# Gathered edge rows in rings of eight buffers, gathered four groups ahead

**Profile.** How to read it: one execution, slowest core, us unless ns; L and a number is a source line. 1 busy time by engine, 2 the same in 40 slices (tenths; PEclk the granted TensorE clock), 3 DMA queues, 4 the chain that set the end, 5 groups by cost and what they waited for, 6 DMA issues and landing times.

```text
span 792.8 us, 15433 instructions
## 1 busy us (share of the span) xinstructions
PE 760.4 (96%) x4340; PEld 551.9 (70%) x4340; DVE 679.9 (86%) x2585; ACT 662.5 (84%) x1483; POOL 572.1 (72%) x599
## 2 busy tenths in 40 slices
PE   2899999999999999999999999999999999999992
PEld 1577777677767777776777776777677677767771
DVE  6889899889889988988998998898899889889951
ACT  4778888888988888898888888898888888988880
POOL 6767777777777777777777777777777777777432
PEclk9999999999999999999999999999999999999997
DMA  6547666665666676666566666657666665765521
GB/s 188 191 165 243 221 188 227 228 212 193 238 232 194 236 235 206 205 231 232 193 246 236 198 220 235 225 191 246 235 197 232 235 216 198 238 237 194 180 102 55
DMA packets 75262, 166.00 MB, mean 209 GB/s; under 512 B 39405, under 2 KB 46853, under 8 KB 62765
## 3 DMA queue, kind: packets, MB, share of 16 engines
q1 hardware_dynamic: 54924, 128.53, 46.4%
q0 software_dynamic: 18816, 36.12, 14.6%
q10 hardware_dynamic: 1440, 0.40, 0.3%
HBM read 90.59 MB, written 76.86 MB: 211 GB/s over the span
## 4 chain that ended last, share of the span: by engine, by line
PE 94%; DVE 2%; ACT 1%; DMA 1%; issue 1%; POOL 0%; ACTq 0%; POOLq 0%; DVEq 0%
PE bO L960 22%; PE bP L947 22%; PE bT L938 17%; PE bE L960 5%; PE bP L997 5%; PE bM L1016 5%; PE bP L1000 5%; PE bM L1014 5%; PE bO L954 3%; PE bM L938 1%; PE bE L954 1%; PE bM L1012 1%; DMA b<-in_L_gnn_msg_b_dram 1%; DVE st L699 1%; POOL out_dram L506 0%
## 5 line engine op out<-in xcount | busy, mean ns | idle before, releaser
L506 POOL DMA_INDIRECT out_dram<-xd,row_idx x192 | 191.4, 997 | 82.5 <-issue 58.8
L501 POOL DMA_INDIRECT xs<-in_x_dram,in_idx x188 | 182.5, 970 | 57.3 <-issue 57.0
L501 POOL DMA_INDIRECT xd<-in_x_dram,in_idx x188 | 177.6, 945 | 57.3 <-issue 52.4
L960 PEld LDWEIGHTS bO<-U,uT 128*128 128x128 f32 x1568 | 195.2, 192 | 31.1 <-issue 23.7
L960 PE MATMUL bO<-U,uT 128*128 128x128 f32 x1568 | 209.1, 276 | 0.0
L947 PE MATMUL bP<-hT,U1a 128*128 128x512 f32 x392 | 205.2, 605 | 2.6 <-ACT hT L556 2.6
L619 ACT ACTIVATE uT<-bP,c 128x512 f32<-128x512 f32 x196 | 133.8, 683 | 54.9 <-PE bP L947 54.9
L852 DVE TENSOR_TENSOR xin<-bO,xin 128x512 f32<-128x512 f32 x196 | 134.2, 685 | 33.6 <-PE bO L960 33.6
L561 ACT ACTIVATE y<-xin,shift,rstd 128x128 f32<-128x128 f32 x344 | 159.9, 494 | 0.0
L699 DVE BATCH_NORM_STATS2 st<-xin 128x6 f32<-128x128 f32 x784 | 155.9, 276 | 2.6 <-DMA xin<-in_x_dram 2.6
L769 DVE TENSOR_SCALAR y<-xin,mean,rstd 128x128 f32<-128x128 f32 x440 | 128.9, 360 | 5.1
(11 more groups left out here) (109 smaller groups left out, 922.4 us busy)
## 6 DMA issues: line engine op xcount, KB each, us to landing
xin<-in_x_dram SPq DMA_DIRECT2D x49, 1024.0 KB
out_dram<-xin SPq DMA_DIRECT2D x48, 1024.0 KB, 4.3
erow_dram<-xd SPq DMA_DIRECT2D x48, 256.0 KB
ea<-in_edge_attr_dram SPq DMA_DIRECT2D x49, 128.0 KB
mask<-mask_dram SPq DMA_DIRECT2D x49, 128.0 KB, 3.2
out_dram<-xd,row_idx POOLq DMA_INDIRECT x192
xs<-in_x_dram,in_idx POOLq DMA_INDIRECT x188
xd<-in_x_dram,in_idx POOLq DMA_INDIRECT x188
```

The costliest lines, as they stand in the source:

```text
L501: pool.indirect_dma_start(t[:, c, :], None, x, bass.IndirectOffsetOnAxis(in_idx[:, g, n, c:c + 1], 0)).then_inc(s_src[g % R], 16)
L506: pool.indirect_dma_start(out, bass.IndirectOffsetOnAxis(table[:, g, c:c + 1], 0), xd[g % R][:, c, :], None, bounds_check=NODES - 1, oob_i ...
L960: last = mm(bank[:, c * D:(c + 1) * D], u[:, c, :], U2[:, :], start=False, stop=c == 3, skip_group_check=seeded)
```

**Old kernel.**

| What | Number |
|---|---|
| Time, median of 3 runs | 795.09 us |
| Time of the profiled execution | 794.61 us |
| Span of its trace | 792.8 us, granted clock 0.99 |
| VectorE, ScalarE, GpSimd busy | 679.9, 662.5, 572.1 us |
| GpSimd: gathers L501, 376 indirect DMAs | 360.1 us busy |
| GpSimd: scatters L506, 192 indirect DMAs of row_idx | 191.4 us busy |
| GpSimd's waits for a plain store ahead of a scatter | 30.7 us in 5 waits, longest 10.4 us |
| VectorE's waits ahead of the scan L876, for TensorE | 24.5 us in 48 waits |
| DMA queue of the gathers and scatters, share of 16 engines | 14.6% |

**Reference program.**

```python
h = jnp.maximum(_layernorm(x, axis=-1), 0.0)
# the layer, applied to h:
row, col = (edge_index[0], edge_index[1])
m_in = jnp.concatenate([h[row], edge_attr], axis=1)
z = jax.nn.relu(m_in @ msg_w1 + msg_b1)
messages = z @ msg_w2 + msg_b2
aggregated = jax.ops.segment_sum(messages, col, num_segments=h.shape[0])
u = jax.nn.relu(jnp.concatenate([h, aggregated], axis=1) @ upd_w1 + upd_b1)
out = x + u @ upd_w2 + upd_b2
```

**Patch.** The rings of `xs` and `xd` get eight buffers in place of four (`RE`), and GpSimd gathers group g+4 in place of g+2 ahead of the scatter of group g-1. Groups 2 and 3 are gathered before its loop. The semaphores of the gathers, scatters and copies of `xd` go by the ring of eight, and SyncE's loop has eight steps in its body in place of four. The rings of `xin` stay at four.

```diff
+    RE, EDGE_AHEAD = 8, 4
...
-        xs = [sb(f"xs{s}", [P, C, D]) for s in range(R)]
-        xd = [sb(f"xd{s}", [P, C, D]) for s in range(R)]
+        xs = [sb(f"xs{s}", [P, C, D]) for s in range(RE)]
+        xd = [sb(f"xd{s}", [P, C, D]) for s in range(RE)]
...
+            for k in range(RE):
+                step(0, k)
+            with sp.Fori(1, LAST // RE - 1) as i:
+                for k in range(RE):
+                    step(i, k)
+            for k in range(RE):
+                step(LAST // RE - 1, k)
+            last_step()
...
+            for n in range(AHEAD, EDGE_AHEAD):
+                gather(0, xs[n], n)
+                gather(1, xd[n], n)
             for g in range(G):
-                n, old = g + AHEAD, g + AHEAD - R
+                n, old = g + EDGE_AHEAD, g + EDGE_AHEAD - RE
                 if n < G:
                     if old >= 0:
                         pool.wait_ge(s_ye, 2 * old + 1)
-                    gather(0, xs[n % R], n)
+                    gather(0, xs[n % RE], n)
                     if old >= 0:
-                        pool.wait_ge(s_scat[n % R], 16 * C * (old // R + 1))
-                        pool.wait_ge(s_keep[n % R], 16 * (old // R + 1))
-                    gather(1, xd[n % R], n)
+                        pool.wait_ge(s_scat[n % RE], 16 * C * (old // RE + 1))
+                        pool.wait_ge(s_keep[n % RE], 16 * (old // RE + 1))
+                    gather(1, xd[n % RE], n)
...
-                    dve.wait_ge(s_src[nxt], landed(g + 1))
-                    stats(nxt, range(T, NT)).then_inc(s_tiles_stats, 1)
+                    dve.wait_ge(s_src[(g + 1) % RE], landed(g + 1))
+                    stats(g + 1, range(T, NT)).then_inc(s_tiles_stats, 1)
```

More of the change, by code:

```diff
@@ L58, in bass_preln_gnn @@
     AHEAD = 2
+    RE, EDGE_AHEAD = 8, 4
     assert 2 * DE == P and C == 4 and T == 16 and 8 < TV < 12
-    assert G == -(-EDGES // GE) and LAST % R == 0
+    assert G == -(-EDGES // GE) and LAST % RE == 0 and RE % R == 0
     NODE_LAST = NODES - GN
@@ L176, in bass_preln_gnn @@
         s_mask = [sem(f"s_mask{s}") for s in range(2)]
-        s_src = [sem(f"s_src{s}") for s in range(R)]
+        s_src = [sem(f"s_src{s}") for s in range(RE)]
         s_store = [sem(f"s_store{s}") for s in range(R)]
-        s_keep = [sem(f"s_keep{s}") for s in range(R)]
-        s_scat = [sem(f"s_scat{s}") for s in range(R)]
+        s_keep = [sem(f"s_keep{s}") for s in range(RE)]
+        s_scat = [sem(f"s_scat{s}") for s in range(RE)]
         s_late, s_back = sem("s_late"), sem("s_back")
@@ L230, in wait, with filled @@
                 eng.wait_ge(s, count)
-        def filled(i, k, slots):
-            return (R // slots) * i + k // slots + 1
+        def filled(i, k, slots, period=R):
+            return (period // slots) * i + k // slots + 1
         def landed(g):
-            return 2 * C * 16 * (g // R + 1) - (C * 16 if g % R == 0 else 0)
+            return 2 * C * 16 * (g // RE + 1) - (C * 16 if g % RE == 0 else 0)
         def node_rows(t, base):
@@ L345, in step @@
             def step(i, k):
-                g = R * i + k
+                g = RE * i + k
                 static = isinstance(g, int)
                 if not static or g > 0:
-                    keep_rows(g - 1, (k - 1) % R)
+                    keep_rows(g - 1, (k - 1) % RE)
                 if not static or g + 3 <= LAST:
                     if not static or g > 0:
-                        sp.wait_ge(s_store[(k - 1) % R], 16 * filled(i, k - 1, R))
+                        sp.wait_ge(s_store[(k - 1) % R], 16 * filled(i, k - 1, R, RE))
                     load_x(NODE_LAST if static and g + 3 == LAST else (g + 3) * GN, (k + 3) % R)
@@ L365, in last_step @@
                 last_before = (LAST - 1) % R
-                keep_rows(LAST - 1, last_before)
+                keep_rows(LAST - 1, (LAST - 1) % RE)
                 sp.wait_ge(s_store[last_before], 16 * filled(0, LAST - 1, R))
@@ L371, in last_step @@
                                  xin[k][:, 4 * q:4 * q + 4, :]).then_inc(s_store[k], 16)
-            for k in range(R):
[L374 to L382, removed]
+            for k in range(RE):
[6 more added lines that the diff above has]
+            last_step()
+            for k in range(RE):
+                sp.wait_ge(s_keep[k], 16 * (LAST // RE))
+            for k in range(R):
                 sp.wait_ge(s_store[k], 16 * (LAST // R + Q * (k == 0)))
@@ L501, in gather @@
                     pool.indirect_dma_start(t[:, c, :], None, x,
-                                            bass.IndirectOffsetOnAxis(in_idx[:, g, n, c:c + 1], 0)).then_inc(s_src[g % R], 16)
+                                            bass.IndirectOffsetOnAxis(in_idx[:, g, n, c:c + 1], 0)).then_inc(s_src[g % RE], 16)
             def scatter(g, table):
                 for c in range(C):
-                    pool.indirect_dma_start(out, bass.IndirectOffsetOnAxis(table[:, g, c:c + 1], 0), xd[g % R][:, c, :], None,
-                                            bounds_check=NODES - 1, oob_is_err=False).then_inc(s_scat[g % R], 16)
+                    pool.indirect_dma_start(out, bass.IndirectOffsetOnAxis(table[:, g, c:c + 1], 0), xd[g % RE][:, c, :], None,
+                                            bounds_check=NODES - 1, oob_is_err=False).then_inc(s_scat[g % RE], 16)
             pool.wait_ge(s_in_idx, 2)
+            for n in range(AHEAD, EDGE_AHEAD):
+                gather(0, xs[n], n)
+                gather(1, xd[n], n)
             for g in range(G):
-                n, old = g + AHEAD, g + AHEAD - R
+                n, old = g + EDGE_AHEAD, g + EDGE_AHEAD - RE
                 if n < G:
@@ L528, in _ @@
                     scatter(g - 1, row_idx)
-            for k in range(R):
-                pool.wait_ge(s_scat[k], 16 * C * (LAST // R))
+            for k in range(RE):
+                pool.wait_ge(s_scat[k], 16 * C * (LAST // RE))
             with pool.If(late != 0):
                 pool.wait_ge(s_store[LAST % R], 16 * (LAST // R + Q))
-                for k in range(R):
-                    pool.wait_ge(s_keep[k], 16 * (LAST // R))
+                for k in range(RE):
+                    pool.wait_ge(s_keep[k], 16 * (LAST // RE))
                 with pool.Fori(0, LAST) as g:
@@ L549, in _ @@
             scatter(LAST, out_idx)
-            pool.wait_ge(s_scat[LAST % R], 16 * C * (LAST // R + 1))
+            pool.wait_ge(s_scat[LAST % RE], 16 * C * (LAST // RE + 1))
         @block.scalar
@@ L568, in norm_tiles, with norm_edges @@
                         last.then_inc(s_y3, 1)
-            def norm_edges(s, r, js):
+            def norm_edges(g, js):
+                s = g % 2
                 for j in js:
-                    t, tile, k = (xs[r], ys, j) if j < C else (xd[r], yd, j - C)
+                    t, tile, k = (xs[g % RE], ys, j) if j < C else (xd[g % RE], yd, j - C)
                     last = nc.scalar.activation(tile[s][:, k, :], t[:, k, :], ACT.Identity,
@@ L610, in _ @@
             act.wait_ge(s_ln, LN)
-            norm_edges(0, 0, range(C))
+            norm_edges(0, range(C))
             act.wait_ge(p_hT, 1)
@@ L637, in group @@
                     act.wait_ge(s_ln, 2 * LN)
-                    norm_edges(0, 0, range(C, NE))
-                norm_edges(s, k % R, range(NE, 2 * C))
+                    norm_edges(0, range(C, NE))
+                norm_edges(g, range(NE, 2 * C))
                 norm_tiles(s, k % R, range(T - 4, T - 3))
@@ L670, in group @@
                     act.wait_ge(s_ln, LN * (g + 3))
-                    norm_edges(1 - s, (k + 1) % R, range(0, C))
+                    norm_edges(g + 1, range(0, C))
                 evac_u(g, 3)
                 if more:
-                    norm_edges(1 - s, (k + 1) % R, range(C, NE))
+                    norm_edges(g + 1, range(C, NE))
                     act.wait_ge(p_hT, Q * g + 5)
@@ L693, in _, with stats @@
             nc.vector.memset(run[1][:, :], 0.0).then_inc(v_init, 1)
-            def stats(r, js):
+            def stats(g, js):
                 for j in js:
-                    t, k = (xin[r], j) if j < T else (xs[r], j - T) if j < T + C else (xd[r], j - T - C)
+                    t, k = ((xin[g % R], j) if j < T else (xs[g % RE], j - T) if j < T + C else
+                            (xd[g % RE], j - T - C))
                     last = nc.vector.bn_stats(st[:, j, :], t[:, k, :])
@@ L860, in group @@
                     dve.wait_ge(s_ln, LN * (g + 2))
-                    stats(nxt, range(T)).then_inc(s_tiles_stats, 1)
-                    dve.wait_ge(s_src[nxt], landed(g + 1))
-                    stats(nxt, range(T, NT)).then_inc(s_tiles_stats, 1)
+                    stats(g + 1, range(T)).then_inc(s_tiles_stats, 1)
+                    dve.wait_ge(s_src[(g + 1) % RE], landed(g + 1))
+                    stats(g + 1, range(T, NT)).then_inc(s_tiles_stats, 1)
                     wait(dve, s_ye, 2 * g)
@@ L901, in group @@
```

(2 more changed lines are left out.)

**Outcome.** Run time stayed within half a per cent, up by 0.37%.

The changed kernel took 797.76 us (median of 6 runs, 795.48 to 798.63) beside 794.99 us for the kernel before: a ratio of 1.0037, with a 95% interval of 1.0023 to 1.0051. It is slower by about 2.8 us. The profiled execution took 798.02 us, with a span of 796.2 us; that of before had a span of 792.8 us, so the two traces differ by 3.4 us.

The account below looks back on a forecast made before the run. The prediction took TensorE to bound the kernel where the change acts. The longer lead removed 0 us and later scatters were made up before an unchanged end, summing to 0 us of 795.1: forecast 795.0 us, range 793.4 to 797.0.

Parts of the forecast that it names:

- TensorE bounds the groups: Every group's scan waits for its TensorE matmul, busy 760.4 of 792.8 us; groups stay 15.32 us apart.
- The lead of the gathers was long enough: Group 48's last gather was issued about 13 us before VectorE read its tile; a longer lead removes 0 us.
- The early scatters come some 16 us later: On GpSimd, 16 more indirect DMAs precede group 0's scatter: 20 us, less the 3.72 us it waited there.
- the backlog is made up near the end: GpSimd regains the 16 us late, having stood idle 8.09 us ahead of the scatter of group 46.
- The end, set by the last group's store and scatter, stays: At the kernel's end, the last group's store and scatter keep their time, so the change adds 0 us.
- the sum: The forecast's total effect over the whole kernel: 0 us out of 795.1 us.
- The way to a slower time that was named: DMA engines crowded, `xin` late, TensorE losing 0.06 us in 49 groups: 3 us, 798.1 us; slower by over 0.2%: chance 0.07.

**Why the prediction was wrong.**

The main cause: the change made the drain with which GpSimd closes the kernel longer, 8.89 us in place of 5.95 us, and that drain is the last thing on the path. It is 2.94 of the 3.4 us by which the two traces differ, and of the size of the 2.8 us between the medians. With GpSimd drained twice before the end, off the path, the closing drain took 0.70 us with the change and without it, both spans were 787.4 us, and the times were 789.35 and 790.05 us (intervals, as ratios to the time before, 0.9913 to 0.9960 and 0.9932 to 0.9965).

- TensorE bounds the groups, and no group gets shorter or longer: right. The scan of group 47 came 0.45 us later, and groups were still 15.3 us apart. Even that need not be the change: in a kernel that only declared unused buffers and semaphores the same scan came at 756.56 us, with the drain at 5.95 us.
- The lead of the gathers was long enough, so a longer one removes nothing: right. The last gather was now issued by 724.6 us, its tile read at 753.34, 29 us later in place of 13, and no group gained by it.
- The early scatters come some 16 us later and the backlog is made up near the end: right. The first scatter moved from 48.58 to 65.39 us, and GpSimd again stood idle ahead of the scatter of group 46, for 10.5 us.
- "The end, set by the last group's store and scatter, stays": this step failed. Store and scatter stayed within 0.45 us, but the kernel doesn't end with the last group's scatter: it ends with this drain. In the trace before, the last scatter instruction was over at 785.2 us of a span of 792.8 us; the sum took those 7.6 us for a constant, and most of them were GpSimd's drain, which the change lengthened.
- The way to a slower time that was named, stores and node loads late and TensorE losing 0.06 us in each group, didn't come about: 0.45 us in 48 groups is below 0.01 us in each. That it named a time near the measured one, 798.1 us, was luck; the loss came by another mechanism.

Which part of the change does it: rings of eight buffers in use, with the old lead of two groups, had a drain of 7.91 us and took 1.0025 of the time before (1.0015 to 1.0035). Eight buffers and twelve semaphores declared but unused left the drain at 5.95 us and the time at 0.9997. So the larger part comes with the longer rings in use, and neither addresses nor the longer lead are needed for it. The run with the old lead also had 11 semaphores signalled by GpSimd's DMAs in place of 9, eight semaphores for the copies of `xd` in place of four, and SyncE's longer loop body; their share was not taken apart. The pieces don't add up, either: the old rings with 17 semaphores signalled by GpSimd's DMAs in place of 9 had 8.24 us, and the full change with only 10 had 8.89 us. Why more buffers or more semaphores make the drain longer stays open; no run varied the number of DMAs.

**What to carry to other kernels.**

Compare the end of the last useful instruction with the end of the span, and find out what stands between: the chain of waits can end short of it. Here GpSimd issued DMAs up to the end, so its closing drain belonged to the path, and changes of rings and of semaphores lengthened it. Two drains added earlier, one amid the kernel and one in an idle stretch of GpSimd shortly before the end, took 5.2 us of the closing drain off the path of the kernel before, and 0.5% off its time; what each of the two does by itself was not tried.

**What the runs showed of the hardware.**

- GpSimd's closing drain took 5.9 to 9.3 us over 588 indirect DMAs, with every transfer landed, and 0.70 us where only 8 DMAs had followed an earlier drain. Idle time doesn't do the drain's work: before, GpSimd stood idle for 8.1, 10.4 and 7.0 us ahead of its last three groups of scatters, and the drain still took 5.95 us.
- Its length was repeated to the nanosecond between kernels: 5.949 us before and with unused buffers and semaphores declared, 8.889 us in the change with 17 and with 10 semaphores.
- The Trainium skill says in "VectorE: DVE Perf Modes", section "The DRAIN you can't avoid", that the drains which the runtime puts into a program's preamble and postamble take about 12 ns, on all five engines. The closing drains here stand at the end of the kernel's own block, so that figure isn't said of them: SyncE's took 13 ns, those of ScalarE, VectorE and TensorE 0.72, 0.73 and 2.29 us, and GpSimd's 5.95 and 8.89 us.
- A stall of GpSimd amid the kernel cost nothing: with the change and the added drains, GpSimd issued nothing for 9.8 us ahead of the scatter of group 23, at 427.04 us, and the scans stayed 15.3 us apart (418.66, 433.98 and 449.30 us).
